# Sorted experts: the first product computed in turned form from weights copied to a fixed place

## Chip, cores, metric

One NeuronCore of one Trainium2 chip runs the whole program. The metric is the device time of one execution in microseconds; the time of the kernel before is the median of 3 runs. All data is float32 in the part that changes.

## The reference

A four-layer model over 2,048 tokens (64 x 32) of width 256. Each layer has a cross attention, a self attention and a feed-forward sublayer. The change touches the feed-forward sublayers of the third and the fourth layer only, two mixtures of experts (called l2f and l3f in the kernel):

```python
# l2f: shared expert and 8 routed ones, hidden width 512, SwiGLU, two experts per token
shared = (silu(x @ sw1) * (x @ sw3)) @ sw2
logits = x @ router.T + bias;  rw, sel = top_k(logits, 2);  rw = softmax(rw)
eo = silu(x @ w1[e]) * (x @ w3[e])           # per expert e
moe = sum_e cw[e] * (eo @ w2[e])
out = moe + shared
# l3f: shared expert as above (width 512, SwiGLU); 8 routed experts of width 256
h = gelu(x @ ew1[e]);  y = h @ ew2[e]        # one first product only
# gates: sigmoid of the router's product, two experts per token
```

## The kernel before

The program is one straight sequence of twelve sublayers; `sorted_experts_ffn` builds the ninth, l2f, and the twelfth, l3f. Each engine has a program of its own (`@block.tensor`, `@block.scalar`, `@block.vector`, ...), written out by Python loops, and they meet at semaphores alone. What stands behind a waiting instruction on its engine waits too.

Tokens are scattered into memory by expert, so that every expert owns blocks of 128 rows; 39 routed blocks (`ROUTED_BLOCKS`) hold all 4,096 choices. With the 16 blocks of the shared expert that makes N = 55 blocks. Their order is 7 shared ones (FIRST = 7), the 39 routed ones, and 9 shared ones (`trailing`). Which expert a routed block belongs to is known on the chip only: the engine loads the number from `expert_i` into a register (`value_load`) and addresses the weights with it. The weights of all 8 experts lie in the on-chip memory: `wr.up` (first product; for SwiGLU a gate half and an up half, "ups"), `wr.down` (second product), and `ws.up`, `ws.down` for the shared expert.

One block n goes through these steps, with C = 2 halves of the 256 features:

- `turn_rows(n)`, PE: two 128x128 transposes of the rows into `ps_x`; `keep_rowsT(n)`, ACT, copies them to `xsT`.
- `up(n)`, PE: the first product. The rows (`xsT`) are the weights that the array holds, the expert's weights stream past, 512 columns wide (256 in l3f's routed blocks), into `ps_g` and for SwiGLU `ps_u`. The result has tokens on the partitions.
- `activate(n)`, ACT: Silu or Gelu of `ps_g` into `hidden`; `gate_hidden(n)`, DVE: times `ps_u`, for SwiGLU only.
- `turn_hidden(n)`, PE: four (two) transposes of `hidden` into `ps_h`; `keep_hiddenT(n)`, DVE, copies them to `hiddenT`.
- `down(n)`, PE: the second product, with `hiddenT` held and `wr.down` streaming, into `ps_d`; `keep_y(n)`, DVE, takes it out, to `y` (routed) or added to x (shared).

For routed blocks DVE also does `name_home` and `dump_empty` (one column each), POOL sends `y` to memory, and SP fetches the rows of the block four further on. The order on PE is written by hand:

```python
at[n] = expert_of_block(n)
up(n, at[n])
if n:
    turn_hidden(n - 1)
if n + 1 < N:
    turn_rows(n + 1)
if n > 1:
    down(n - 2, at[n - 2])
```

`up(n)` waits until block n-1 has left `ps_g` and `ps_u` (`hidden_ready`), `down` until `ps_d` is free (`y_ready`); there is one of each. In the first four blocks DVE also works through routing tables (`best_two`, `positions`, `block_table`, `block_rows`, `empty_slots`), one short instruction after another. In the last ones it adds the routed results to x (`combine`).

## Time and profile before

| | us |
|---|---|
| median of 3 runs (lowest, highest) | 3397.52 (3393.85, 3400.02) |
| the profiled execution's own time | 3404.03 |
| its span, first to last instruction | 3402.2 |
| l2f, from its first `up` to its last `down` | 2316.6 to 2642.9 of the span |
| l3f, the same | 3213.1 to 3398.0 of the span |

Times in the trace are microseconds from the start of the span. PE is the matrix engine, PEld its loading of the held operand, which can run beside a product. A float32 matrix product in the code stands in the trace as two passes, each with a load of its own; a transpose is one pass. DVE, ACT, POOL and SP are the vector, scalar, general and DMA-issuing engines; a q behind a name means its instruction queue.

### The profile page before, as it was taken

The numbers are of one execution on the slowest core, as the hardware profiler recorded it, in microseconds if no ns is written. First come the engines' busy times: TensorE is split into PE (matmuls) and PEld (weight loads), VectorE is DVE, ScalarE is ACT, GpSimd is POOL, SyncE is SP. The second block draws the span as 40 slices with busy tenths as digits, with TensorE's granted clock in tenths as the row PEclk, the third lists the DMA queues.
The fourth block names the chain that finished last, engine by engine and source line by source line (L and its number), as shares of the span: only waits on it lengthen the run. The fifth ranks groups of instructions, "written<-read, shape, count | busy, mean of one in ns | idle before, by whom it ended". The sixth has DMA issues, their size and how long they took to land. (4 is left out here: it accounts for less than half of the span.)

```text
span 3402.2 us, 105709 instructions
## 1 busy us (share of the span) xinstructions
PE 3212.0 (94%) x39150; PEld 2578.8 (76%) x39150; DVE 2261.8 (66%) x7473; ACT 1460.8 (43%) x4214; POOL 1051.6 (31%) x1684
## 2 busy tenths in 40 slices
PE   8979899999997999999999999889999999998899
PEld 6758787788776888888778778776666787877676
DVE  3766325777757888888847777775334577777655
ACT  2335335666633333333336656552111455555432
POOL 0114112333343444444523333344111111114441
PEclk8999899999988999999999999898999999999799
DMA  5654331112202000000011111006111111110333
GB/s 205 211 180 173 114 113 60 59 56 71 66 32 116 2 2 2 2 2 2 2 43 42 49 45 59 2 17 241 47 45 68 36 40 40 43 42 2 99 104 113
DMA packets 145873, 225.27 MB, mean 66 GB/s; under 512 B 14216, under 2 KB 121480, under 8 KB 143816
## 3 DMA queue, kind: packets, MB, share of 16 engines
q1 hardware_dynamic: 138816, 203.16, 18.5%
q0 software_dynamic: 6816, 18.69, 1.5%
q8 instruction: 177, 2.90, 0.3%
q14 instruction: 64, 0.52, 0.1%
HBM read 201.03 MB, written 38.74 MB: 70 GB/s over the span
## 5 line engine op out<-in xcount | busy, mean ns | idle before, releaser
L3398 POOL TENSOR_TENSOR l1fu_second_weighed<-l1fu_second,l1fu_parts 128x256 bf16<-128x256 bf16 x384 | 275.2, 744 | 339.0 <-DVE l1fu_second L3646 335.6
L3450 PEld LDWEIGHTS l1fu_ps_u<-l1f_xnT_all,l1f_key_in 128*128 128x128 f32 x2048 | 249.8, 193 | 7.7 <-issue 1.5
L3450 PE MATMUL l1fu_ps_u<-l1f_xnT_all,l1f_key_in 128*128 (+1 forms) x2048 | 251.4, 277 | 0.0
L3519 ACT COPY l1fu_plane<-l1fu_ps_p 128x512 f32<-128x512 f32 x128 | 74.9, 585 | 260.8 <-PE l1fu_ps_p L3440 260.8
L3641 DVE TENSOR_TENSOR l1fu_first<-l1fu_index,l1fu_counted 128x1024 bf16<-128x1024 bf16 x128 | 165.2, 1291 | 17.3 <-PE l1fu_ps_p L3440 15.1
L3461 PE MATMUL l1fu_ps_y<-l1f_key_out,l1fu_units_rest 128*128 128x256 f32 x704 | 171.5, 388 | 1.6 <-DVE l1fu_units_rest L3654 1.6
L3461 PEld LDWEIGHTS l1fu_ps_y<-l1f_key_out,l1fu_units_rest 128*128 128x128 f32 x704 | 127.7, 190 | 21.9 <-issue 2.9
L3440 PE MATMUL l1fu_ps_p<-l1fu_second_weighed,l1fu_first 64*128 64x32 bf16 x6144 | 114.5, 192 | 22.9 <-POOL l1fu_second_weighed L3398 14.9
L1073 ACT ACTIVATE l1x_scores<-l1x_scores,l1x_minus_big 128x257 f32<-128x257 f32 x256 | 129.1, 516 | 12.0 <-DVE l1x_minus_big L1159 10.4
L1073 ACT ACTIVATE l2x_scores<-l2x_scores,l2x_minus_big 128x257 f32<-128x257 f32 x256 | 129.1, 516 | 12.0 <-DVE l2x_minus_big L1159 10.4
L1073 ACT ACTIVATE l3x_scores<-l3x_scores,l3x_minus_big 128x257 f32<-128x257 f32 x256 | 128.6, 505 | 10.8 <-DVE l3x_minus_big L1159 9.7
L3440 PEld LDWEIGHTS l1fu_ps_p<-l1fu_second_weighed,l1fu_first 64*128 64x128 bf16 x6144 | 99.7, 96 | 41.1 <-issue 28.2
L3109 DVE TENSOR_TENSOR l2f_hidden<-l2f_hidden,l2f_ps_u 128x512 f32<-128x512 f32 x55 | 37.8, 687 | 138.5 <-PE l2f_ps_u L2851 138.5
L893 PE MATMUL l1x_ps_s<-l1x_ctx_sb,weights 128*128 128x256 f32 x480 | 113.6, 379 | 0.0
L893 PE MATMUL l3x_ps_s<-l3x_ctx_sb,weights 128*128 128x256 f32 x480 | 113.6, 379 | 0.0
L893 PE MATMUL l2x_ps_s<-l2x_ctx_sb,weights 128*128 128x256 f32 x480 | 113.5, 379 | 0.0
L903 PE MATMUL l3x_ps_kv<-weights,l3x_ctx_sb 128*128 128x256 f32 x480 | 113.5, 379 | 0.0
L903 PE MATMUL l1x_ps_kv<-weights,l1x_ctx_sb 128*128 128x256 f32 x480 | 113.5, 379 | 0.0
L903 PE MATMUL l2x_ps_kv<-weights,l2x_ctx_sb 128*128 128x256 f32 x480 | 113.5, 379 | 0.0
L2934 ACT ACTIVATE l2f_hidden<-l2f_ps_g 128x512 f32<-128x512 f32 x55 | 32.8, 597 | 165.6 <-PE l2f_ps_g L2851 165.6
L1152 DVE CUSTOM_DVE_ANT_0 l1x_scores<-l1x_ps_s,l1x_bias 128x257 f32<-128x257 f32 x256 | 93.5, 421 | 14.1 <-PE l1x_ps_s L921 13.8
L1152 DVE CUSTOM_DVE_ANT_0 l2x_scores<-l2x_ps_s,l2x_bias 128x257 f32<-128x257 f32 x256 | 93.6, 422 | 14.0 <-PE l2x_ps_s L921 13.8
(759 smaller groups left out, 8653.1 us busy)
## 6 DMA issues: line engine op xcount, KB each, us to landing
rows_by_expert<-in_zeros_dram SPq DMA_DIRECT2D x1, 17544.0 KB
l0x_ctxT<-in_ctx_T_dram SPq DMA_DIRECT2D x32, 514.0 KB, 5.1
l0x_ctx_rows<-in_ctx_dram SPq DMA_DIRECT2D x64, 256.0 KB, 3.3
l0f_w<-in_L_ffn_w_dram SPq DMA_DIRECT2D x16, 1024.0 KB, 5.1
l1x_ctx_sb<-in_ctx_T_dram SPq DMA_DIRECT2D x60, 256.0 KB, 3.2
l2x_ctx_sb<-in_ctx_T_dram SPq DMA_DIRECT2D x60, 256.0 KB, 3.0
l3x_ctx_sb<-in_ctx_T_dram SPq DMA_DIRECT2D x60, 256.0 KB, 2.7
l1x_mask_raw<-in_mask_int_dram SPq DMA_DIRECT2D x16, 514.0 KB, 4.2
```

The lines of the kernel that those rows point to most:

```text
L893: last = nc.tensor.matmul(dst[:, oc, :], wt["k"][:, c, oc * P:oc * P + P], context_of(at)[:, c, :], start=(c == 0), stop=(c == C - 1))
L903: last = nc.tensor.matmul(dst[:, kc, :], context_of(at)[:, c, kc * P:kc * P + P], wt["v"][:, c, :], start=(c == 0), stop=(c == C - 1))
L1073: last = nc.scalar.activation(scores[:, b, r, :], scores[:, b, r, :], ACT.Exp, bias=minus_big[:, b, r:r + 1], accum_out=rsum[:, b, r:r + 1])
L1152: last = nc.vector.tensor_tensor_reduce(scores[:, b, r], ps_s[:, r, 0:KEYS], bias[:, b] if mask else bias[:], 1.0, MASKED, ALU.add, ALU.ma ...
L2934: nc.scalar.activation(rows, ps_g[:, 0:w.hidden], ACT.Silu).then_inc(s["activated"], 1)
L3109: nc.vector.tensor_tensor(hidden[:, n % 2, 0:w.hidden], hidden[:, n % 2, 0:w.hidden], ps_u[:, 0:w.hidden], ALU.mult).then_inc(s["hidden_re ...
L3398: last = nc.gpsimd.tensor_tensor(second_weighed[:, k % 2, part], second[:, k % 2], parts[:, 1 - par, part, TC * k:TC * k + TC].unsqueeze(2 ...
L3440: last = nc.tensor.matmul(ps_p[:, half, :, token], first[rows, k % 2, token, :], second_weighed[rows, k % 2, part, token, :], start=(part ...
L3450: last = nc.tensor.matmul(ps_u[:, k % 2, j, :], key_in[:, c, JS * k + j, :], xnT_all[:, c, bass.ts(tile, P)], start=(c == 0), stop=(c == C ...
L3461: last = nc.tensor.matmul(ps_y, units[par][k][:, j, :], key_out[:, JS * k + j, :], start=(k + j == 0), stop=(k == K - 1 and j == JS - 1))
L3519: nc.scalar.copy(plane[:, par].rearrange("p j (h n) -> p h j n", h=2)[:, :, :, TC * k:TC * k + TC], ps_p).then_inc(s["plane_kept"], 1)
L3641: nc.vector.tensor_tensor(first[:, k % 2], index[:, par, TC * k:TC * k + TC].unsqueeze(2).broadcast_to([P, TC, P]), counted[:].unsqueeze(1 ...
```

## The change

The first product is computed the other way round. `up(n)` now holds 128x128 pieces of the expert's weights and streams the 128 rows of `xsT`, so that the result comes out with hidden units on the partitions, which is the form that `down` holds. `turn_hidden`, `ps_h`, `keep_hiddenT` and `hiddenT` are gone. The pieces of a routed block's weights are first copied to a tile at a fixed address, `placed_up`, since `up` would otherwise load its held operand through a register: for SwiGLU (l2f) DVE does it in two halves, in front of and behind `gate_hidden` of the block before, into a single buffer; in l3f ACT does it behind `keep_rowsT`, two blocks ahead, into two buffers. `down(n - 1)` takes the place of `down(n - 2)`: the pipeline is a block shorter.

```diff
-            def up(n, at):
+            def up(n):
                 w = weights_of(n)
+                b = order[n][1]
+                weights = placed_up[:, b % halves] if is_routed(n) else ws.up[:, 0]
...
                 for a, dst in enumerate((ps_g, ps_u)[:w.ups]):
-                    for c in range(C):
-                        last = nc.tensor.matmul(dst[:, 0:w.hidden], xsT[:, n % 2, c, :],
-                                                w.up[:, at, a, c, :].rearrange("p e n -> p (e n)"),
-                                                start=(c == 0), stop=(c == C - 1))
+                    if is_routed(n):
+                        pe.wait_ge(s["gates_placed" if a == 0 else "ups_placed"], b + 1)
+                    for hc in range(w.hidden // P):
+                        units = slice(hc * P, hc * P + P)
+                        for c in range(C):
+                            last = nc.tensor.matmul(dst[:, units], weights[:, a, c, units], xsT[:, n % 2, c, :],
+                                                    start=(c == 0), stop=(c == C - 1))
                     last.then_inc(s["gate_up_ready" if a == 0 else "up_ready"], 1)
...
-                up(n, at[n])
-                if n:
-                    turn_hidden(n - 1)
+                up(n)
                 if n + 1 < N:
                     turn_rows(n + 1)
-                if n > 1:
-                    down(n - 2, at[n - 2])
+                if n:
+                    down(n - 1, at[n - 1])
...
+            def place_gates(b):
+
+                if b == 0:
+                    act.wait_ge(s["experts_ready"], 1)
+                    act.wait_ge(wr.loaded, wr.all_loaded)
+                after(act, s["gate_up_ready"], FIRST + b - 1 if b > 1 else 0)
+                at = bass.ds(act.value_load(expert_i[0:1, b:b + 1], min_val=0, max_val=E - 1), 1)
+                nc.scalar.copy(placed_up[:, b % 2, 0].rearrange("p c n -> p (c n)"),
+                               wr.up[:, at, 0].rearrange("p e c n -> p (e c n)")).then_inc(s["gates_placed"], 1)
...
                 activate(n)
                 if n + 1 < N:
                     keep_rowsT(n + 1)
+                if not wr.swiglu and 0 <= n + 2 - FIRST < RB:
+                    place_gates(n + 2 - FIRST)
...
+            def place_half(b, a):
+
+                at = bass.ds(dve.value_load(expert_i[0:1, b:b + 1], min_val=0, max_val=E - 1), 1) if a == 0 else placing
+                nc.vector.tensor_copy(placed_up[:, 0, a].rearrange("p c n -> p (c n)"),
+                                      wr.up[:, at, a].rearrange("p e c n -> p (e c n)")).then_inc(
+                                          s["gates_placed" if a == 0 else "ups_placed"], 1)
+                return at
...
-            def keep_hiddenT(n):
-                w = weights_of(n)
-                dve.wait_ge(s["hidden_turned"], n + 1)
-                after(dve, s["down_ready"], n - 1)
-                nc.vector.tensor_copy(hiddenT[:, n % 2, 0:w.hidden // P].rearrange("p h n -> p (h n)"),
-                                      ps_h[:, 0:w.hidden]).then_inc(s["hiddenT_ready"], 1)
...
             for n in range(N):
+                placing_next = wr.swiglu and 0 <= n + 1 - FIRST < RB
+                if placing_next:
+                    b = n + 1 - FIRST
+                    if b == 0:
+                        dve.wait_ge(s["experts_ready"], 1)
+                        dve.wait_ge(wr.loaded, wr.all_loaded)
+                    else:
+                        dve.wait_ge(s["gate_up_ready"], n + 1)
+                    placing = place_half(b, 0)
                 gate_hidden(n)
+                if placing_next:
+                    if b:
+                        dve.wait_ge(s["up_ready"], swiglu_blocks(n + 1))
+                    place_half(b, 1)
                 if is_routed(n):
                     name_home(order[n][1])
                 if n:
-                    keep_hiddenT(n - 1)
-                if n > 1:
-                    keep_y(n - 2, merged_by(n))
+                    keep_y(n - 1, merged_by(n))
```

What stands in a row on each engine changes as follows; the number in front of an operation is its line in its own kernel, and an ISA or REGISTER_ALU row is work with the register that holds the expert.

On PE, one routed block of l2f from the loading of its expert's number on, before:

```order
L2840 TENSOR_LOAD l2f_expert_i
L2840 ISA x2
L2851 ISA
L2851 MATMUL l2f_ps_g<-l2fr_w_up,l2f_xsT 128x512
L2851 ISA
L2851 MATMUL l2f_ps_g<-l2fr_w_up,l2f_xsT 128x512
L2851 ISA
L2851 MATMUL l2f_ps_u<-l2fr_w_up,l2f_xsT 128x512
L2851 ISA
L2851 MATMUL l2f_ps_u<-l2fr_w_up,l2f_xsT 128x512
L2861 MATMUL l2f_ps_h<-const,l2f_hidden 128x128 x4
L2829 MATMUL l2f_ps_x<-const,l2f_xs 128x128 x2
```

and of the change, to the first of its four second products:

```order
L2841 TENSOR_LOAD l2f_expert_i
L2841 ISA x2
L2858 MATMUL l2f_ps_g<-l2f_xsT,l2f_placed_up 128x128 x8
L2858 MATMUL l2f_ps_u<-l2f_xsT,l2f_placed_up 128x128 x8
L2830 MATMUL l2f_ps_x<-const,l2f_xs 128x128 x2
L2868 ISA
L2868 MATMUL l2f_ps_d<-l2fr_w_down,l2f_hidden 128x256
```

Four wide products became sixteen narrow ones, the four transposes of `hidden` are gone, and the second product reads `hidden` itself.

On DVE, one routed block of l2f, before:

```order
L3109 TENSOR_TENSOR l2f_hidden<-l2f_hidden,l2f_ps_u 128x512
L3093 SCALAR_TENSOR_TENSOR l2f_home<-l2f_xs,l2f_expert_of 128x1
L3116 COPY l2f_hiddenT<-l2f_ps_h 128x512
L3128 COPY l2f_y<-l2f_ps_d 128x256
L3101 SCALAR_TENSOR_TENSOR l2f_home_u<-l2f_home,l2f_filled,l2f_dump 128x1
```

and of the change:

```order
L3112 TENSOR_LOAD l2f_expert_i
L3112 ISA x2
L3113 ISA
L3113 COPY l2f_placed_up<-l2fr_w_up 128x1024
L3124 TENSOR_TENSOR l2f_hidden<-l2f_hidden,l2f_ps_u 128x512
L3113 ISA
L3113 COPY l2f_placed_up<-l2fr_w_up 128x1024
L3099 SCALAR_TENSOR_TENSOR l2f_home<-l2f_xs,l2f_expert_of 128x1
L3135 COPY l2f_y<-l2f_ps_d 128x256
L3107 SCALAR_TENSOR_TENSOR l2f_home_u<-l2f_home,l2f_filled,l2f_dump 128x1
```

The copy of 512 columns from `ps_h` left; a register load and two copies of 1,024 columns from one place of the on-chip memory to another came, one of them ahead of the gating.

On ACT, two routed blocks of l3f, before and then one block of the change:

```order
L2936 ACTIVATE l3f_hidden<-l3f_ps_g 128x256
L2924 COPY l3f_xsT<-l3f_ps_x 128x256
L2936 ACTIVATE l3f_hidden<-l3f_ps_g 128x256
L2924 COPY l3f_xsT<-l3f_ps_x 128x256
```

```order
L2930 ACTIVATE l3f_hidden<-l3f_ps_g 128x256
L2918 COPY l3f_xsT<-l3f_ps_x 128x256
L2945 TENSOR_LOAD l3f_expert_i
L2945 ISA x2
L2946 ISA
L2946 COPY l3f_placed_up<-l3fr_w_up 128x512
```

A register load and a copy of 512 columns stand behind the copy of the turned rows, in front of the next block's Gelu.

## Rows read from the trace of the kernel before

**Rows 1.** The page's first part: busy time of each engine.

```profile
PE 3212.0 (94%) x39150; PEld 2578.8 (76%) x39150; DVE 2261.8 (66%) x7473; ACT 1460.8 (43%) x4214; POOL 1051.6 (31%) x1684
```

**Rows 2.** Windows: stretch, length, busy of PE PEld DVE ACT POOL, clock, DMA.

```profile
2358.00:2600.00 242.00, 242.00 (x913) 151.50 (x912) 80.63 (x202) 40.33 (x83) 37.39 (x39) 1.00 0.13 41
...
3255.00:3354.00 99.00, 99.00 (x523) 82.61 (x522) 47.20 (x164) 33.91 (x84) 36.87 (x39) 1.00 0.32 99
```

**Rows 3.** Timeline of a routed block of l2f: start, length, what, [idle before].

```profile
2449.95 1.89 PE L2870 MATMUL l2f_ps_d<-l2fr_w_down,l2f_hiddenT 128*128 x8
...
2451.68 1.88 PE L2851 MATMUL l2f_ps_g<-l2fr_w_up,l2f_xsT 128*128 x4
...
2453.40 1.88 PE L2851 MATMUL l2f_ps_u<-l2fr_w_up,l2f_xsT 128*128 x4
...
2455.11 0.60 PE L2861 MATMUL l2f_ps_h<-const,l2f_hidden 128*128 128x128 f32 x4
...
2455.39 0.69 DVE L3109 TENSOR_TENSOR l2f_hidden<-l2f_hidden,l2f_ps_u 128x512 f32<-128x512 f32 x1 [2.95 <-PE l2f_ps_u L2851]
...
2455.55 0.38 PE L2829 MATMUL l2f_ps_x<-const,l2f_xs 128*128 128x128 f32 x2
...
2457.50 1.88 PE L2851 MATMUL l2f_ps_g<-l2fr_w_up,l2f_xsT 128*128 x4
```

**Rows 4.** Timeline of a routed block of l3f.

```profile
3262.37 1.03 PE L2851 MATMUL l3f_ps_g<-l3fr_w_up,l3f_xsT 128*128 x4
...
3263.43 0.38 ACT L2936 ACTIVATE l3f_hidden<-l3f_ps_g 128x256 f32<-128x256 f32 x1 [2.22 <-PE l3f_ps_g L2851]
3263.45 0.38 PE L2829 MATMUL l3f_ps_x<-const,l3f_xs 128*128 128x128 f32 x2
...
3263.87 0.37 ACT L2924 COPY l3f_xsT<-l3f_ps_x 128x256 f32<-128x256 f32 x1
3264.37 0.78 PEld L2851 LDWEIGHTS l3f_ps_g<-l3fr_w_up,l3f_xsT 128*128 128x128 f32 x4
...
3264.53 1.03 PE L2851 MATMUL l3f_ps_g<-l3fr_w_up,l3f_xsT 128*128 x4
```

**Rows 5.** Line 3450, 128-column float32 products of the second layer's feed-forward, and one group's timeline.

```profile
L3450 PEld LDWEIGHTS l1fu_ps_u<-l1f_xnT_all,l1f_key_in x2048: 186/192/338, 1053.4 to 1675.9; 128*128 128x128 f32 x187
L3450 PE MATMUL l1fu_ps_u<-l1f_xnT_all,l1f_key_in x2048: 272/275/422, 1053.8 to 1676.0; 128*128 x140, 128*128 128x128 f32 x47
...
1302.71 1.95 PE L3450 MATMUL l1fu_ps_u<-l1f_xnT_all,l1f_key_in 128*128 x16
```

**Rows 6.** Timeline: places of l2f and l3f where PE idles.

```profile
2327.33 0.41 PE L2809 MATMUL l2f_ps_r<-l2f_chosen_in,const 128*128 128x32 f32 x2 [0.32 <-DVE l2f_earlier_in L3000]
...
2341.07 1.10 PE L2851 MATMUL l2f_ps_g<-l2fs_w_up,l2f_xsT 128*128 128x512 f32 x2 [1.11 <-DVE l2f_hidden L3109]
...
2638.39 1.97 PE L2870 MATMUL l2f_ps_d<-l2fs_w_down,l2f_hiddenT 128*128 128x256 f32 x8 [0.17 <-DVE x_sb L3124]
2640.97 1.96 PE L2870 MATMUL l2f_ps_d<-l2fs_w_down,l2f_hiddenT 128*128 128x256 f32 x8 [0.61 <-DVE x_sb L3124]
...
3224.88 0.41 PE L2809 MATMUL l3f_ps_r<-l3f_chosen_in,const 128*128 128x32 f32 x2 [0.79 <-DVE l3f_earlier_in L3000]
```

**Rows 7.** By line or tile, min/median/max ns: register loads and the nearest copies.

```profile
L2840 PEldq FUSED_REGOPS  x78: 151/151/173, 2356.6 to 3339.5; - x78
L2840 PEldq SEQ_ASSERT  x78: 18/18/28, 2356.8 to 3339.7; - x78
L2840 PEldq TENSOR_LOAD <-l2f_expert_i x39: 296/301/494, 2356.0 to 2575.6; - x39
...
L3116 DVE COPY l3f_hiddenT<-l3f_ps_h x55: 417/425/692, 3225.4 to 3394.3; 128x256 f32<-128x256 f32 x39, 128x512 f32<-128x512 f32 x16
...
L2074 DVE TENSOR_SCALAR l0x_e<-l0x_e x16: 274/294/296, 69.6 to 232.1; 128x256 f32<-128x256 f32 x16
...
L3519 ACT COPY l1fu_plane<-l1fu_ps_p x128: 580/585/587, 1079.5 to 1707.3; 128x512 f32<-128x512 f32 x128
```

More of the change, by code:

```diff
@@ L2645, in sorted_experts_ffn @@
             chosen_ready ranked positions_ready experts_ready blocks_ready dump_ready scattered
-            turned xsT_ready gate_up_ready up_ready activated hidden_ready hidden_turned hiddenT_ready
+            turned xsT_ready gate_up_ready up_ready activated gates_placed ups_placed hidden_ready
             down_ready y_ready home_named home_ready first_added combined x_stored""")
@@ L2664, in sorted_experts_ffn @@
         xsT = sb("xsT", [P, 2, C, P])
-        hidden = sb("hidden", [P, 2, HMAX])
-        hiddenT = sb("hiddenT", [P, 2, HMAX // P, P])
+        hidden = sb("hidden", [P, 2, HMAX // P, P])
+        halves = 1 if wr.swiglu else 2
+        placed_up = sb("placed_up", [P, halves, wr.ups, C, wr.hidden])
         y = sb("y", [P, RING, D])
@@ L2849, in up @@
                 for a, dst in enumerate((ps_g, ps_u)[:w.ups]):
-                    for c in range(C):
-                        last = nc.tensor.matmul(dst[:, 0:w.hidden], xsT[:, n % 2, c, :],
-                                                w.up[:, at, a, c, :].rearrange("p e n -> p (e n)"),
-                                                start=(c == 0), stop=(c == C - 1))
-                    last.then_inc(s["gate_up_ready" if a == 0 else "up_ready"], 1)
-            def turn_hidden(n):
-                pe.wait_ge(s["hidden_ready"], n + 1)
-                after(pe, s["hiddenT_ready"], n)
-                for hc in range(weights_of(n).hidden // P):
-                    last = nc.tensor.transpose(ps_h[:, hc * P:hc * P + P], hidden[:, n % 2, hc * P:hc * P + P], ident)
-                last.then_inc(s["hidden_turned"], 1)
+                    if is_routed(n):
[5 more added lines that the diff above has]
+                                                    start=(c == 0), stop=(c == C - 1))
+                    last.then_inc(s["gate_up_ready" if a == 0 else "up_ready"], 1)
             def down(n, at):
@@ L2866, in down @@
                 HC = w.hidden // P
-                pe.wait_ge(s["hiddenT_ready"], n + 1)
+                pe.wait_ge(s["hidden_ready"], n + 1)
                 after(pe, s["y_ready"], n)
                 for hc in range(HC):
-                    last = nc.tensor.matmul(ps_d[:, 0:D], hiddenT[:, n % 2, hc, :],
+                    last = nc.tensor.matmul(ps_d[:, 0:D], hidden[:, n % 2, hc, :],
                                             w.down[:, at, hc, :].rearrange("p e n -> p (e n)"),
@@ L2888, in _ @@
                 at[n] = expert_of_block(n)
-                up(n, at[n])
-                if n:
-                    turn_hidden(n - 1)
+                up(n)
                 if n + 1 < N:
                     turn_rows(n + 1)
-                if n > 1:
-                    down(n - 2, at[n - 2])
+                if n:
+                    down(n - 1, at[n - 1])
                 if n < 2:
                     ranks(n + 2)
-            turn_hidden(N - 1)
-            down(N - 2, at[N - 2])
             down(N - 1, at[N - 1])
@@ L2929, in activate @@
                 act.wait_ge(s["gate_up_ready"], n + 1)
-                after(act, s["hidden_turned"], n - 1)
-                rows = hidden[:, n % 2, 0:w.hidden]
+                after(act, s["down_ready"], n - 1)
+                rows = hidden[:, n % 2].rearrange("p h n -> p (h n)")[:, 0:w.hidden]
                 if w.swiglu:
@@ L3108, in gate_hidden @@
                     dve.wait_ge(s["up_ready"], swiglu_blocks(n + 1))
-                    nc.vector.tensor_tensor(hidden[:, n % 2, 0:w.hidden], hidden[:, n % 2, 0:w.hidden],
-                                            ps_u[:, 0:w.hidden], ALU.mult).then_inc(s["hidden_ready"], 1)
-            def keep_hiddenT(n):
-                w = weights_of(n)
-                dve.wait_ge(s["hidden_turned"], n + 1)
-                after(dve, s["down_ready"], n - 1)
-                nc.vector.tensor_copy(hiddenT[:, n % 2, 0:w.hidden // P].rearrange("p h n -> p (h n)"),
-                                      ps_h[:, 0:w.hidden]).then_inc(s["hiddenT_ready"], 1)
+                    units = hidden[:, n % 2].rearrange("p h n -> p (h n)")[:, 0:w.hidden]
+                    nc.vector.tensor_tensor(units, units, ps_u[:, 0:w.hidden], ALU.mult).then_inc(s["hidden_ready"], 1)
             def keep_y(n, merged):
@@ L3178, in _ @@
                     combine(i, n)
-            keep_hiddenT(N - 1)
-            keep_y(N - 2, NT)
             keep_y(N - 1, NT)
```

4 lines of the change are left out of this document (2 added, 2 removed).

## Prediction

> **What bounds the kernel now.** The page's first part says that PE is busy for 94% of the span and everything else much less [rows 1], so I read PE first, stage by stage. [...]
>
> [...] In l2f, `ps_g` starts at 2451.68 and again at 2457.50: a block takes 5.82 us [rows 3]. In it `up` takes 1.72 for each half (2451.68 to 2453.40, four passes of 0.43), the four transposes of `hidden` 0.44 (2455.11 to 2455.55), those of the rows 0.22, and `down` 1.73 (2449.95 to 2451.68): together 5.83, with nothing left over. A routed block of l3f takes 2.16 (3262.37 to 3264.53) [rows 4]: four passes of 256 columns for each product at 1.73 / 8 = 0.216 [rows 3], two transposes of each kind at 0.109, sum 2.16.
>
> **The new first product.** It streams the same columns (2 x 16 passes of 128 instead of 8 of 512), but loads 32 pieces instead of 8, each taking some 0.19 us. Whether those hide is what decides the change. The second layer's feed-forward already runs this form: loads last 192 ns in the median there, and still 16 passes fit in 1.95 us, of which the last is 0.275 long, so the spacing is (1.95 - 0.275) / 15 = 0.1117 us [rows 5]. The wide form pays 0.43 / 4 = 0.1074 per 128 columns. So the loads are hidden but for 4%.
>
> An l2f block, and every shared block, gets 32 x 0.1117 = 3.574 in place of 3.436, which is +0.138, and loses 0.437 of transposes: -0.299, and so 5.52. A routed block of l3f gets 8 x 0.1117 = 0.894 in place of 0.864, +0.030, and loses 0.218: -0.188, and so 1.975. For the pass I take 0.1117; the bounds are 0.109, a transpose's spacing [rows 3], and 0.1117 with one pass per group of 16 starting a pass late (+0.11 per half), if the semaphore in front of `ps_u` holds up the early load of its first piece.
>
> [...]
>
> **What the removed and added work hides behind.** Let S be the start of `up(n)` in l2f. The next `up` wants to start at S + 5.52. A group's last result is seen by ACT 0.04 after its end and by DVE 0.11 after it: `ps_u` ends at 2453.40 + 1.88 = 2455.28, the gating starts at 2455.39 [rows 3].
>
> DVE, l2f. The gate half is done at S + 1.79, visible at S + 2.0. Then the register load: from its start to the end of the check some 0.8 us, by the first starts 2356.0, 2356.6 and 2356.8 [rows 7]. The copy of 1,024 columns is not in this trace. From above: 425 ns for 256 and at most 692 for 512 out of PSUM are 158 fixed and 1.04 per column, which makes 1.23 us; from below: 294 ns for 256 from on-chip memory in L2074 [rows 7] is 0.53 per column over the same fixed part, 0.70 us. I take 0.7, since L2074 is also f32, one source, memory to memory. So the gates are placed at S + 3.5 (4.0 at worst), wanted at S + 5.52. The gating becomes possible at S + 3.574 + 0.163 + 0.11 = 3.85 and ends at 4.53 (4.7), wanted at about S + 5.4. The ups are placed at 5.3 (5.9), wanted at S + 5.52 + 1.79 = 7.3. Then `name_home`, `keep_y` at S + 5.8, right behind its `down`, `dump_empty`, and DVE is free by 6.5, before the next wait at 7.5. Everything is covered by PE, by 0.7 to 0.9 us at the tightest place, the gating; beyond that each microsecond of lateness per block costs 39 us. Price: nothing. The removed `keep_hiddenT` gives nothing either. What is behind the new wait of DVE is `name_home`, for which SP's fetch of the rows four blocks on waits; it comes some 0.8 us later, of four blocks of time.
>
> ACT and PE, l3f: this loop is tight. Let U be the end of `up(n)` (the last pass's start + 0.112). Gelu starts at U + 0.2; `turn_rows` of the next block fills U to U + 0.22, visible at 0.42 (now: ends at 3263.83, the copy starts at 3263.87). That copy stands behind the 0.38 of Gelu and so starts at 0.5 to 0.6, and ends at 0.87 to 0.97. Now, PE's load follows the end of this copy by 3264.37 - 3264.24 = 0.13, and the product follows the load by 0.16, exactly when the engine gets free [rows 4]. So `up` could start at 1.16 to 1.26 if both latencies hold in full, against the U + 0.22 + 0.86 = 1.08 that PE wants. Part of them is register work in front of the wide product, which goes; I put the loss at 0.02 us per block, with 0 and 0.18 as bounds. ACT's own row is then the new load and copy: 512 columns cost 0.585 [rows 7], so placing ends at about U + 0.6 + 0.8 + 0.6 = 2.0 when the sequencer runs ahead, and at 2.3 when the load waits until the row copy is done; the next Gelu wants 1.975 + 0.2 = 2.18. Bounds 0 and 0.12. I take 1.995 per block, -0.17.
>
> **First and last blocks.** In block 3 of l2f PE waits 1.11 us for DVE's chain of table steps (idle in front of 2341.07), and l3f has the same chain; it is unchanged, so this block keeps its length and the 0.30 is not gained there. In block 1 PE idles 0.32 (l2f) and 0.79 (l3f) in front of `ranks`, where `down(0)` will now stand: gained. Of the two waits for `x_sb` at the end the smaller, 0.17, falls away with one block of depth, while the other, 0.61, stays [rows 6].
>
> **The sum.** l2f: 55 x -0.299 = -16.4; +0.30 - 0.32 - 0.17 = -0.2; together -16.6. l3f: 16 shared blocks x -0.299 = -4.8; +0.30 - 0.79 - 0.17 = -0.7; 39 x -0.17 = -6.6; together -12.1. All: -28.7 us. Against the profiled execution's own 3404.03 (span 3402.2 and 1.8 around it) that is 3375.3; that execution was 6.5 above the median, so against the median 3397.52 I get 3368.8, 0.84% less.
>
> **Rivals.**
> - *l3f does not gain, or loses.* The copy of the turned rows, Gelu and the placing are late by the upper bounds: 0.18 + 0.12, so a period of 2.0 to 2.27 instead of 1.995, 0 to +11 us on the sum above (0.28 x 39). For it: PE has no slack before that load now, and two transposes that stood between `up` and `turn_rows` are gone. Against: 0.13 + 0.16 holds work that goes. The time is 3373 to 3380.
> - *Slower: placing on DVE sets the pace of l2f.* The copy takes much longer than rows tell, for instance because POOL's sends and DVE contend for the memory. DVE's work in a block is 0.8 for the load, 2c for the two copies, 0.69 for the gating [rows 3] 0.42 for `keep_y` (256 columns [rows 7]) and some 0.4 for the two single columns, 2.3 + 2c. It passes PE's 5.52 at c = 1.6; the rest of the change gains 17.1, so all is eaten up when the block takes 5.82 + 17.1 / 39 = 6.26, at c = 2.0, three times the 0.7 taken. At c = 2.5 the block takes 7.33: (7.33 - 5.82) x 39 - 17.1 = +42, so 3440. For it: no such copy runs in these stages now. Against: two bounds from rows, both below 1.3.
> - *Loads not hidden.* If each pass lasted as long as its load, 0.192, an l2f or shared block would gain 32 x 0.08 = 2.6 us, and an l3f routed one 0.64: 71 x 2.6 + 39 x 0.64 = +210, so 3580. Against it stand 2,048 passes of line 3450 [rows 5]. [...]
> - *Every group's first pass late* (the upper bound of the pass): +0.22 per l2f and shared block, +0.11 per l3f routed block, +20: 3389. Groups that follow a busy PE show nothing of it.
>
> **How the numbers follow.** As forecast (3365 to 3373): 0.62. l3f not gaining (3373 to 3380): 0.21. First passes late or another loss of most of the gain (3384 to 3397): 0.07. Slower by DVE: 0.06, by loads: 0.02. More than forecast, down to 3360: 0.02. The range 3362 to 3383 takes the first two and the run-to-run spread of some 3 us. What a measurement can tell from no change is about 0.2%, 6.8 us: faster 0.87, same 0.05, slower 0.08.
>
> **What would show it.** Starts of `ps_g` 5.52 apart in l2f and 1.98 to 2.0 in l3f's routed blocks; passes 0.112 apart; no row of PE waiting for `placed_up`; DVE's copy at 0.7 us; block 3 still 7.1 long. Wrong it is if PE's rows in l2f name DVE as releaser, or passes stand at 0.19 or more apart, or l3f's `ps_g` waits for `xsT` by over 0.1 us a block.

## The result: 1% faster, just below the forecast range

| | us |
|---|---|
| changed kernel, median of 4 runs (lowest, highest) | 3360.57 (3352.42, 3366.85) |
| kernel before, median of 4 runs | 3395.68 (3388.64, 3400.02) |
| ratio, 95% interval | 0.9898 [0.9873, 0.9923] |
| the profiled execution's own time, its span | 3364.06, 3362.3 |

The kernel got 35.1 us faster in these medians. A second comparison (below) gave 31.9. The forecast was 28.7, a ratio of 0.9916, inside the interval; the time of 3368.8 was 8.2 too high (1.8 of it because the kernel before has a lower median here than the 3397.52 that the forecast started from), and the lower end of the range, 3362, was missed by 1.4. The prediction had given "More than forecast, down to 3360" a chance of 0.02.

The profile after. First the page's first part, then two windows (columns as in [rows 2]) in the routed blocks of l2f and of l3f:

```profile
PE 3176.4 (94%) x40648; PEld 2689.8 (80%) x40648; DVE 2253.6 (67%) x7441; ACT 1482.0 (44%) x4253; POOL 1051.4 (31%) x1684
```

```profile
2356.00:2600.00 244.00, 244.00 (x1861) 234.92 (x1861) 113.73 (x254) 42.95 (x89) 37.24 (x39) 1.00 0.18 58
...
3253.00:3352.00 99.00, 99.00 (x727) 91.84 (x726) 39.86 (x126) 42.21 (x97) 27.81 (x30) 1.00 0.43 132
```

PE is as full as before at the full granted clock of 1.00 (before, it was busy for 242.00 of 242.00 us and for 99.00 of 99.00 [rows 2]), with twice the instructions, and its loads now fill 96% of the l2f window (63% in [rows 2]). So a routed block's time is the sum of its PE passes in both kernels, and the gain is not a wait that went: PE has less to do. The timeline of a routed block of l2f, where [rows 3] stood before:

```profile
2452.30 0.38 PE L2830 MATMUL l2f_ps_x<-const,l2f_xs 128*128 128x128 f32 x2
...
2452.52 1.89 PE L2868 MATMUL l2f_ps_d<-l2fr_w_down,l2f_hidden 128*128 x8
2452.57 0.69 DVE L3124 TENSOR_TENSOR l2f_hidden<-l2f_hidden,l2f_ps_u 128x512 f32<-128x512 f32 x1 [0.44 <-PE l2f_ps_u L2858]
...
2453.18 0.69 DVE L3113 COPY l2f_placed_up<-l2fr_w_up 128x1024 f32 x1
...
2454.25 1.95 PE L2858 MATMUL l2f_ps_g<-l2f_xsT,l2f_placed_up 128*128 128x128 f32 x16
2454.45 0.42 DVE L3135 COPY l2f_y<-l2f_ps_d 128x256 f32<-128x256 f32 x1 [0.46 <-PE l2f_ps_d L2868]
...
2456.03 1.95 PE L2858 MATMUL l2f_ps_u<-l2f_xsT,l2f_placed_up 128*128 128x128 f32 x16
...
2456.97 0.69 DVE L3113 COPY l2f_placed_up<-l2fr_w_up 128x1024 f32 x1 [1.97 <-PE l2f_ps_g L2858]
2457.71 0.25 PEld L2830 LDWEIGHTS l2f_ps_x<-const,l2f_xs 128*128 128x128 f32 x2
2457.82 0.38 PE L2830 MATMUL l2f_ps_x<-const,l2f_xs 128*128 128x128 f32 x2
```

`ps_x` to `ps_x` is 2457.82 - 2452.30 = 5.52 (5.82 before). The two products take 3.57 together (2454.25 to 2456.03 to 2457.82), 0.14 more than the two wide ones, and the 0.44 of transposes is gone. DVE's two copies take 0.69; the second ends at 2453.87, and `ps_u`, which needs it, starts at 2456.03. l3f's routed blocks in PE's timeline, where [rows 4] stood:

```profile
3262.59 1.13 PE L2858 MATMUL l3f_ps_g<-l3f_xsT,l3f_placed_up 128*128 128x128 f32 x8
3263.56 0.38 PE L2830 MATMUL l3f_ps_x<-const,l3f_xs 128*128 128x128 f32 x2
3263.78 1.03 PE L2868 MATMUL l3f_ps_d<-l3fr_w_down,l3f_hidden 128*128 x4
3264.64 1.05 PE L2858 MATMUL l3f_ps_g<-l3f_xsT,l3f_placed_up 128*128 128x128 f32 x8
3265.53 0.38 PE L2830 MATMUL l3f_ps_x<-const,l3f_xs 128*128 128x128 f32 x2
3265.75 1.03 PE L2868 MATMUL l3f_ps_d<-l3fr_w_down,l3f_hidden 128*128 x4
3266.62 0.62 PE L2858 MATMUL l3f_ps_g<-l3f_xsT,l3f_placed_up 128*128 128x128 f32 x4
```

Blocks of 2.05 and 1.98 follow each other; the mean over 34 of them is 2.004. In the longer ones the first product's second pass starts late: at 3262.78, 0.18 behind the first in place of 0.11 (the group is 1.13 long in place of 1.05). The waits between 3228 and 3306, which are the 39 routed blocks, say for what (us in total, times, longest):

```profile
ACT l3f_placed_up L2946 <- issue: 7.6, 36, 0.5
PEld l3f_ps_g L2858 <- ACT l3f_xsT L2918: 3.5, 19, 0.2
```

19 times the load waits for ACT's copy of the turned rows, 0.18 us on average and up to 0.2; the longest blocks are only 0.08 above 1.975, so the products still under way hide most of it: `ps_d`, whose last pass starts at 3262.38 and is 0.38 long, runs on to 3262.76. Over the 39 blocks these waits are 3.5 / 39 = 0.09 us a block, just under the 0.1 that the prediction named as a sign of being wrong.

**Where the time went.** In the table a block's length goes from one start of `ps_g` to the next; "first" is blocks 0 to 6, "rest" is from block 54's `ps_g` to the end of the sublayer. A sublayer's length goes from the first to the last record that writes one of its tiles; the 26.5 us ahead of block 0 are the same in all four columns and have no row.

| us | l2f before | after | l3f before | after |
|---|---|---|---|---|
| first seven blocks | 42.01 | 42.67 | 43.02 | 41.87 |
| the 39 from block 7 on | 226.88 | 215.21 | 86.41 | 78.94 |
| the 8 from block 46 on | 46.54 | 44.15 | 44.60 | 43.38 |
| rest | 10.91 | 8.04 | 10.91 | 8.04 |
| whole sublayer | 352.8 | 336.6 | 211.4 | 198.7 |

The two sublayers gain 16.3 + 12.7 = 29.0 (the sums of the four parts). Block 0 runs in part at the lower level of the granted clock and differs from execution to execution: in l2f it took 6.1 us at a granted clock of 0.76 in this profile of the kernel before, and 6.8 to 7.1 at 0.65 to 0.68 in four others, which is why the first row of l2f shows a loss here. The other ten, whose code is the same, went from 2810.5 to 2799.6, and their time at the lower level, a granted clock of 0.50, from 164 to 152 us.

### The profile page after: what moved, and what is told of

The parts are those of the page before. It is cut to its first block and busy times, and to the rows that moved or that the text cites. A ratio compares the mean times of both kernels' runs of the same rounds, so it can differ in the third digit from the quotient of the medians.

```text
span 3362.3 us, 108615 instructions
## 1 busy us (share of the span) xinstructions
PE 3176.4 (94%) x40648; PEld 2689.8 (80%) x40648; DVE 2253.6 (67%) x7441; ACT 1482.0 (44%) x4253; POOL 1051.4 (31%) x1684
## 5 line engine op out<-in xcount | busy, mean ns | idle before, releaser
L1073 ACT ACTIVATE l1x_scores<-l1x_scores,l1x_minus_big 128x257 f32<-128x257 f32 x256 | 129.1, 516 | 12.1 <-DVE l1x_minus_big L1159 10.4
L3113 DVE COPY l2f_placed_up<-l2fr_w_up 128x1024 f32 x78 | 53.8, 690 | 76.2 <-PE l2f_ps_g L2858 72.7
```

The costliest lines, as they stand in the source:

```text
L1073: last = nc.scalar.activation(scores[:, b, r, :], scores[:, b, r, :], ACT.Exp, bias=minus_big[:, b, r:r + 1], accum_out=rsum[:, b, r:r + 1])
```

## Experiments

Edits are against the changed kernel. The kernel before was timed beside them on the same chip each time; the first four runs share its 27 runs, median 3393.86 (3379.59 to 3410.83). Where no ratio is given a kernel was timed once, and its trace is what is read.

**1. Both kernels again, unchanged.** They widen the comparison.

> The kernel before, unchanged, as a control. Theory A (the two changed sublayers gained 29.0 us, as worked out; the rest of the measured 35.1 comes from sublayers that are the same in both kernels, whose share of half-clock time differs from execution to execution): ratio to itself 1.000, l2f and l3f again 352.8 and 211.4 us long in its trace, but the sum of the other ten sublayers off the 2810.5 us of the first profile by some us either way. Theory B (the change itself speeds the other sublayers up): the other ten take 2810 again within 2 us.

> The changed kernel, unchanged, with more rounds. Theory A: 29 us less in the median (ratio 0.9915, and 0.990 to 0.993 with the spread), l2f and l3f 336.5 and 198.7 us long within 1 us, the other ten sublayers anywhere in the range that the kernel before covers. Theory B: 35 us or more less (ratio 0.9898 or below), the other ten sublayers again at about 2800 us, 10 below the kernel before.

The kernel before against itself: ratio 1.0001 [0.998, 1.0022]. The changed one: 3364.49, 0.9906 [0.9883, 0.9929], so 31.9 us. l2f and l3f took 336.3 and 198.6. The ten other sublayers took 2809.6 and 2798.5, both within 1.1 of the first pair: on this point the traces came out as theory B says, while the time, 0.9906, lies in the range of theory A (its interval holds both). Experiment 8 goes on with it.

**2. The change in one sublayer at a time**, the other keeping its old function (here for `only_l2f`):

```diff
-        sorted_experts_ffn(core, "l3f", ("L3_ffn_router", "L3_ffn_router_bias", "sigmoid"),
+        sorted_experts_ffn_before(core, "l3f", ("L3_ffn_router", "L3_ffn_router_bias", "sigmoid"),
```

> The change in l2f alone; l3f stands as before. By the terms of the prediction l2f is 16.6 us shorter (336.3), l3f is 211.4 as before, total -16.6 us, ratio 0.9951. Under theory B the other ten sublayers are shorter too and the total is -22 us or more.

> The change in l3f alone; l2f stands as before. By the terms of the prediction l3f is 12.1 us shorter (199.3; the first profile of the change had 198.7), l2f is 352.8 as before, total -12.1 us, ratio 0.9964. Under theory B the total is below that by several us, or the ten others gain only here or only with l2f changed.

l2f alone: 0.9949 [0.993, 0.9968], 17.3 us; l3f alone: 0.9962 [0.9942, 0.9981], 12.9 us. In the traces l2f is 336.3 and l3f 199.5, the same as when both are changed, and the other one is as before (212.2 and 352.9). The parts add: 30.2. By the time, l2f alone is nearer to the 16.6 of theory A than to the 22 of B, but the ten other sublayers took 2796.5 and 2796.7.

**3. DVE's copies doubled and tripled** (l2f; the same data written again; the edit for three times):

```diff
+                for r in range(2):
+                    nc.vector.tensor_copy(placed_up[:, 0, a].rearrange("p c n -> p (c n)"),
+                                          wr.up[:, at, a].rearrange("p e c n -> p (e c n)")).then_inc(copied, 1)
+                    dve.wait_ge(copied, (2 * b + a) * 2 + r + 1)
```

> Each placing copy on DVE in l2f is done twice, one after the other. DVE's work per block is 2.3 + 2c with c = 1.45 now: 5.2 us, still under PE's 5.52. If the cover is as the prediction worked out, a routed block of l2f stays at 5.52 to 5.6 us. Rival: the gating, which stands behind the gate copy, has less cover than 0.7 us, and the block grows by most of the added 0.75 (6.1 or more).

> Each placing copy three times, c = 2.25: DVE's work is 6.8 us per block and passes PE's. The prediction's rival (DVE sets the pace, 2.3 + 2c) expects blocks of 6.7 to 6.9 us in l2f, 46 to 54 us more than the change, slower than the kernel before by some 20. If only the gating's place counted, 5.52 + some 0.4.

Doubled, l2f stays at 336.2 us and its blocks at 5.52 (the program took 3365.39): 1.4 us more of DVE work per block cost nothing. Tripled, blocks take 5.73 on average, not the 6.7 to 6.9 expected, and l2f 344.7; the program took 3377.15 (3400.51 for the kernel before). DVE's timeline of one block:

```profile
2403.74 1.42 DVE L3115 COPY l2f_placed_up<-l2fr_w_up 128x1024 f32 x2 [0.31 <-issue]
2405.19 0.69 DVE L3118 COPY l2f_placed_up<-l2fr_w_up 128x1024 f32 x1
2405.80 0.68 DVE L3129 TENSOR_TENSOR l2f_hidden<-l2f_hidden,l2f_ps_u 128x512 f32<-128x512 f32 x1
2406.40 1.41 DVE L3115 COPY l2f_placed_up<-l2fr_w_up 128x1024 f32 x2
2407.85 0.69 DVE L3118 COPY l2f_placed_up<-l2fr_w_up 128x1024 f32 x1
2408.46 0.21 DVE L3100 SCALAR_TENSOR_TENSOR l2f_home<-l2f_xs,l2f_expert_of 128x1 f32<-128x1 f32 x1
2408.59 0.42 DVE L3140 COPY l2f_y<-l2f_ps_d 128x256 f32<-128x256 f32 x1
2408.92 0.21 DVE L3108 SCALAR_TENSOR_TENSOR l2f_home_u<-l2f_home,l2f_filled,l2f_dump 128x1 uint32<-128x1 f32 x1
2409.44 0.69 DVE L3115 COPY l2f_placed_up<-l2fr_w_up 128x1024 f32 x1 [0.31 <-issue]
```

Here DVE sets the pace: 5.70 from first copy to first copy. Three copies take 2.06 (2403.74 to 2405.80, 2406.40 to 2408.46), so the rest is 5.70 - 4.12 = 1.58, not the 2.3 of the prediction. An instruction starts some 0.08 before the one ahead of it ends (2405.80 against 2405.88), and the register load, which starts at 2408.7, falls under `keep_y` and `dump_empty` but for 0.31. DVE's own limit is then 1.58 + 2c: c would have to reach 1.97 to pass 5.52.

**4. What holds a pass.** The first product streams the 128 rows as two times 64, each with its own load, so twice the loads and the same columns:

```diff
-                        for c in range(C):
-                            last = nc.tensor.matmul(dst[:, units], weights[:, a, c, units], xsT[:, n % 2, c, :],
-                                                    start=(c == 0), stop=(c == C - 1))
+                        for half in range(2):
+                            rows = slice(64 * half, 64 * half + 64)
+                            cols = slice(hc * P + 64 * half, hc * P + 64 * half + 64)
+                            for c in range(C):
+                                last = nc.tensor.matmul(dst[:, cols], weights[:, a, c, units],
+                                                        xsT[:, n % 2, c, rows], start=(c == 0), stop=(c == C - 1))
```

> In the first product the 128 rows stream in two groups of 64, with the same piece of weights loaded for each: twice the passes of half the columns. If a pass of 128 columns at 0.112 us is held by its load (and not by its columns, 0.107), a pass of 64 columns costs 0.112 too or a little less: l2f's up 7.1 us, a block 9.1, and the kernel 71 x 3.57 + 39 x 0.89 = 288 us slower than the change. If the load hides fully at any width, a pass costs 0.054 to 0.06 and nothing changes by more than 30 us.

3670.6 us, some 306 above the changed kernel; l2f blocks of 9.05, l3f's routed ones of 2.82. From PE's timeline of l2f:

```profile
2457.01 3.68 PE L2861 MATMUL l2f_ps_g<-l2f_xsT,l2f_placed_up 128*128 128x64 f32 x32
2460.53 1.73 PE L2861 MATMUL l2f_ps_u<-l2f_xsT,l2f_placed_up 128*128 128x64 f32 x14
```

A pass of 64 columns costs (2460.53 - 2457.01) / 32 = 0.110, one of 128 costs 3.57 / 32 = 0.1116. Half the columns buy nothing. Either the load sets the pace, or any pass costs 0.11 at least. Three rows of the first sublayer, in the trace of the kernel before and at a granted clock of 1.00, tell these apart (a length runs from the first start to the last end of a group, so the spacing of its passes is the length less one pass, divided by the count less one):

```profile
19.82 2.37 PE L1727 MATMUL l0x_bank<-weights 128*128 128x1 f32 x20
54.60 0.68 PE L1791 MATMUL l0x_bank<-l0x_g,l0x_ctx_sel 128*64 128x32 f32 x16
57.16 0.60 PE L1727 MATMUL l0x_bank<-l0x_xnT,l0x_vectors 128*1 128x128 f32 x4
```

With one pass being 0.25, 0.22 and 0.27 long, the spacings are (2.37 - 0.25) / 19 = 0.112, (0.68 - 0.22) / 15 = 0.03 and (0.60 - 0.27) / 3 = 0.11. A single column streamed behind a load of 128 columns costs 0.112 too; with 64 loaded and 32 streamed, which the code sends by turns to two halves of the partitions, a pass costs 0.03, so 0.11 is no floor for every pass; and 128 columns streamed behind a load of one cost 0.11. So here a load of 128 columns costs as much as streaming 128 columns, 0.11, and a pass that has both takes 0.1116: the two run side by side. Of the passes with a load of 128, those that stream 1 or 64 columns (0.112 and 0.110) go at the pace of the load, though a load's own record is 192 ns long. At the lower level of the granted clock passes stand further apart: in the first block of l2f in `rows_in_halves`, at a granted clock of 0.50, those of 64 columns by 6.85 / 32 = 0.214 (2306.54 to 2313.39).

**5. The turned product without what it saves.** The hidden units are still turned, into a bank that nobody reads:

```diff
+            def turn_for_nothing(n):
+                pe.wait_ge(s["hidden_ready"], n + 1)
+                for hc in range(weights_of(n).hidden // P):
+                    nc.tensor.transpose(ps_h[:, hc * P:hc * P + P], hidden[:, n % 2, hc, :], ident)
...
                 up(n)
+                if n:
+                    turn_for_nothing(n - 1)
```

> The change, with the four (two) transposes of hidden still done by PE, into a bank that nothing reads. It tells the two terms of a block apart. By the prediction they cost 0.109 us each: l2f's block 5.96, l3f's routed one 2.21 us; l2f 336.3 + 55 x 0.437 = 360.3, l3f 198.7 + 16 x 0.437 + 39 x 0.218 = 214.2 us, both above the kernel before (352.8 and 211.4), by the 4% that narrow passes cost. Rival: the turned product costs nothing by itself, and the blocks come out at the old 5.82 and 2.17.

3402.56 us (median of the kernel before, timed with it, 3398.09). Blocks of 5.96 and 2.19, against 5.82 and 2.17 before; l2f 359.3, l3f 212.3 (360.3 and 214.2 were expected, and 2.21 for the short block). PE's timeline:

```profile
2450.48 1.95 PE L2858 MATMUL l2f_ps_u<-l2f_xsT,l2f_placed_up 128*128 128x128 f32 x16
2452.26 0.60 PE L2865 MATMUL l2f_ps_h<-const,l2f_hidden 128*128 128x128 f32 x4
2452.70 0.38 PE L2830 MATMUL l2f_ps_x<-const,l2f_xs 128*128 128x128 f32 x2
```

By itself the turned form costs 0.14 per l2f block, as costed (+0.138), and 0.02 to 0.03 per routed block of l3f (+0.030 costed). Inside a block the whole gain is the transposes that it makes unneeded, 0.44 in l2f.

**6. The pipeline a block longer again, in l3f** (`down(n - 2)`, three buffers of `hidden`):

```diff
-                if n:
-                    down(n - 1, at[n - 1])
+                if n >= LAG:
+                    down(n - LAG, at[n - LAG])
```

> In l3f alone the second product stays two blocks behind, as before the change, with three buffers for hidden. If the gain is the passes alone, routed blocks of l3f stay at 2.00 us and shared ones at 5.52; only block 1 idles again in front of ranks (0.3 to 0.8 us) and the end keeps both waits (0.2): l3f 199.7 instead of 198.7. Rival: the shorter pipeline itself saves time in each block, and blocks grow by 0.05 us or more.

> The kernel with the longer pipeline in l3f once more. Its first profile had l3f at 202.5 us, of which 1.6 came from passes at half the clock in block 2, behind 1.3 us of idle PE in block 1. If the idle time brings that on, block 2 is again 7.2 us long; if it was chance, 5.6 us.

Of these two runs of the same kernel (3383.34 and 3365.02 us), l3f took 202.5 in the first, where block 2 ran in part at the lower clock level (7.22 in place of 5.59, a granted clock of 0.76 over it in place of 1.00), and 201.0 in the second, against 198.7. The idle time ahead of block 2 was there both times (1.32 and 1.08 us), so in these two runs it does not by itself bring the lower clock on. Routed blocks stayed at 2.00 in both. PE's timeline of the second at the end of l3f:

```profile
3351.72 1.89 PE L2870 MATMUL l3f_ps_d<-l3fs_w_down,l3f_hidden 128*128 128x256 f32 x8
3354.22 1.97 PE L2870 MATMUL l3f_ps_d<-l3fs_w_down,l3f_hidden 128*128 128x256 f32 x8 [0.61 <-DVE x_sb L3134]
3356.79 1.97 PE L2870 MATMUL l3f_ps_d<-l3fs_w_down,l3f_hidden 128*128 128x256 f32 x8 [0.61 <-DVE x_sb L3134]
```

Two second products wait here for the single `ps_d`; with the shorter pipeline one does. Ahead of them, PE's timeline of block 1, in `longer_again` and then in the changed kernel:

```profile
3194.40 0.38 PE L2832 MATMUL l3f_ps_x<-const,l3f_xn_all 128*128 128x128 f32 x2
3195.86 0.41 PE L2812 MATMUL l3f_ps_r<-l3f_chosen_in,const 128*128 128x32 f32 x2 [1.08 <-DVE l3f_earlier_in L3009]
```

```profile
3195.77 0.38 PE L2830 MATMUL l3f_ps_x<-const,l3f_xn_all 128*128 128x128 f32 x2
3195.99 1.89 PE L2868 MATMUL l3f_ps_d<-l3fs_w_down,l3f_hidden 128*128 128x256 f32 x8
3197.72 0.30 PE L2810 MATMUL l3f_ps_r<-l3f_chosen_in,const 128*128 128x32 f32 x2
```

The shorter pipeline itself is worth 2.3 us here (201.0 - 198.7), where 1.0 was expected. The second product that leaves the tail does not vanish, it moves to block 1, and two idle stretches go: in block 1 the 3195.86 - 3194.62 = 1.24 between the transposes (0.22 from 3194.40) and `ps_r`, and at the end one `x_sb` wait, which costs 3356.79 - 3354.22 - 1.73 = 0.84. Together 2.1 of the 2.3.

**7. A version that is shorter in both sublayers.** `better` copies the next rows ahead of the activation on ACT (l3f's routed blocks), gives `down` two banks in turn, and spreads DVE's table steps over blocks 2 to 4 in place of 2 and 3. `better_two_banks` also lets l3f's routed first products alternate between `ps_g` and `ps_u`, since ACT's new order makes `hidden_ready` later:

```diff
-        ps_d, ps_r = ps("ps_d", [P, 512]), ps("ps_r", [P, 512])
+        ps_ds, ps_r = ps("ps_d", [P, 2, 512]), ps("ps_r", [P, 512])
...
+                if rows_first:
+                    keep_rowsT(n + 1)
...
+                if n == 4:
+                    empty_slots()
...
-                after(pe, s["hidden_ready"], n)
-                for a, dst in enumerate((ps_g, ps_u)[:w.ups]):
+                after(pe, s["hidden_ready"], n - 1 if alternates(n) and alternates(n - 1) else n)
+                for a, dst in enumerate([first_bank(n)] if alternates(n) else (ps_g, ps_u)[:w.ups]):
```

> The change and three edits of its leftovers. DVE's table steps are spread over blocks 2 to 4 instead of 2 and 3: block 3 of each sublayer falls from 7.1 and 7.2 to 5.6 us, -3.1 in all. ACT copies the turned rows ahead of Gelu in l3f's routed blocks: 1.975 us instead of a mean of 2.00, -1.0. A second buffer for the second product's result takes the bank that was freed: the last wait goes, -0.8 in each. l2f 334.2, l3f 195.8 us; in all -4.9 against the change (ratio to the kernel before 0.9892). Rival for the table steps: block_table alone (3.6 us) still holds up block 3 by half a microsecond.

> This is the kernel `better` with one more edit: in l3f the routed blocks' first products alternate between two pairs of accumulators, so that the product of one half no longer waits for the activation of the half before, which the rows' copy now stands ahead of. The theory that the 2.14 us of a routed l3f block in `better` come from the single pair of accumulators gives 1.975 us a block, l3f at 196 us (202.4 in `better`, 198.7 in the changed kernel) and l2f unchanged at 334 us; together some 5 us below the changed kernel, a ratio to the kernel before near 0.989. The rival, that the rows' copy ahead of the activation makes ScalarE itself late (its copies, activation and rows in a chain), leaves the blocks at 2.1 us or more and l3f at 202 us, and the ratio at 0.990 to 0.991.

`better`: 3364.36, 0.9906 [0.9883, 0.993]; l2f 334.2, l3f 202.4. Block 3 fell from 7.11 to 5.52 and the rest from 8.04 to 7.19, as meant, but l3f's routed blocks grew to 2.14 where 1.975 was expected (l3f 195.8). Its waits between 3253 and 3299, and then a line of PE's timeline in l2f:

```profile
PEld l3f_ps_g L2859 <- ACT l3f_xsT L2919: 6.3, 21, 0.3
```

```profile
2347.47 0.44 PE L2831 MATMUL l2f_ps_x<-const,l2f_xs 128*128 128x128 f32 x2 [0.18 <-DMA l2f_xs<-rows_by_expert]
```

The first row names the copy of the rows, which had ended 0.4 earlier: the wait is the one for the activation now behind it. That was an inference until `better_two_banks`, which removes just this wait: routed blocks of 1.975 (3260.39 to 3262.36 in its PE timeline), l3f 195.7, l2f 334.1, and no wait of PE left among its rows of 3240 to 3299.

```profile
3260.39 1.05 PE L2865 MATMUL l3f_ps_g<-l3f_xsT,l3f_placed_up 128*128 128x128 f32 x8
...
3262.36 1.05 PE L2865 MATMUL l3f_ps_u<-l3f_xsT,l3f_placed_up 128*128 128x128 f32 x8
```

It took 3360.47, ratio 0.9892 [0.9858, 0.9926]. Its 5.5 us over the change are shown by the lengths of the two sublayers (529.7 against 535.3); the medians of the timed runs can't tell the two apart. The row of l2f is a new wait: the first routed blocks' rows land later, which takes back 0.2 to 0.4 us in block 6.

**8. The ten sublayers that were not touched.** Both profiles of the kernel before had them at 2810 us, nearly all of changed kernels at 2797 to 2803. Three more of before and one of after:

> The kernel before, unchanged, profiled once more, for the ten sublayers whose code the change does not touch. Both profiles of it so far give 2810 us for these ten, ten of the twelve profiles of changed kernels 2797 to 2803. If that is the chance of the granted clock, profiles of the kernel before fall anywhere in 2796 to 2815 us, and their first sublayer, which lies ahead of everything that was changed, anywhere in 225 to 237 us. If the change shortens other sublayers too, the kernel before stays at 2809 us or more.

> The same once more: by chance of the granted clock the ten unchanged sublayers take anywhere in 2796 to 2815 us; by an effect of the change on them the kernel before stays at 2809 us or more.

> The same once more: by chance 2796 to 2815 us for the ten unchanged sublayers, by an effect of the change on them 2809 us or more in the kernel before.

> The changed kernel, profiled once more: l2f 336.4 and l3f 198.7 us by either theory; the ten unchanged sublayers 2796 to 2815 us by chance of the granted clock, 2796 to 2803 us if the change shortens them.

The ten took 2798.0, 2810.3 and 2809.4 in the kernel before, 2802.9 in the changed one (l2f 336.3, l3f 200.0). By the expectations' terms one of the three new profiles of before, 2798.0, speaks for chance; the other two fit either theory. Over all profiles four of five of before lie at 2809 or more and one of thirteen of the changed kernels, so the sample leans the other way without settling it. The first sublayer carries most of it: 232.8 us on average in before and 228.9 in the changed kernels, against 2574.7 (2568.5 to 2577.0) and 2572.4 (2564.7 to 2578.3) for the nine others. Its window in `before_third`, and then in `again_after`:

```profile
0.00:229.00 229.00, 203.06 (x1828) 151.70 (x1828) 140.66 (x417) 70.91 (x262) 22.50 (x52) 0.96 0.61 203
```

```profile
0.00:229.00 229.00, 198.21 (x1828) 148.56 (x1828) 142.63 (x421) 71.07 (x262) 23.15 (x53) 0.98 0.62 204
```

The same instructions get a granted clock of 0.96 or 0.98, and the sublayer takes 229.4 or 225.5 us. `longer_pipeline_l3f` and `better_two_banks`, changed kernels both, had 236.9 and 235.0. No engine does anything there that the change touches. Between 20 and 70 us the granted clock was 0.76, 0.76, 0.83, 0.83 and 0.93 in the five profiles of before, and all of 0.76, 0.83, 0.90 and 0.93 occur among the changed kernels as well: `longer_pipeline_l3f` and `better_two_banks` have the 0.76 of the first profile of before. Where it was 0.76 the sublayer took 233.8 to 236.9, where it was 0.93 it took 225.5 to 226.8 (232.9 in `before_fifth`). So the same code has both lengths in either kernel, and the length goes with the granted clock; what sets the clock there is not shown.

The timed runs say the same of the whole program. Of the 65 timed runs of before whose granted clock is on record, the eleven with 0.964 to 0.966 took 3399.3 to 3411.3 us, the six with 0.972 to 0.974 took 3379.6 to 3389.2. At the same granted clock of 0.968, eleven runs of before have a median of 3395.7 and six of the changed kernel 3365.6: 30.1 us. Two of the four changed runs of the first comparison, 3352.42 and 3357.09, had a clock of 0.971, the highest of the changed kernel's eleven. A straight line of time against the time at the lower level, through all 65 and the changed kernel's 11, puts the change at an estimated 31.9 us at equal clock, with a 95% interval of some 2 either way.

## Why the prediction was right or wrong

- **The pass**, 0.1117 from [rows 5]: 3.57 / 32 = 0.1116 measured, 0.11 for half the columns too. Right, and the rival of unhidden loads (0.192 a pass, 3580) is refuted: 128 columns cost 4% more than a quarter of the 0.43 of 512.
- **The l2f block**, 5.82 - 0.299 = 5.52: measured 5.52, routed and shared; its two halves (+0.138 and -0.437) were separated by `turns_kept`. l2f as a whole -16.3 against -16.6 (-17.2 by the means of five profiles and three).
- **The ends.** The forecast took +0.30 in block 3, -0.32 in block 1, and -0.17 at the end, and a share of -0.299 for every other block. Block 3 stayed at 7.1 as said. The rest shrank by 2.87, where -0.47 was counted (one second product left the tail), and the first blocks gained less or lost, since that product now stands among them. Only the sum was about right. The waits were read from the idle column, which starts at the modelled end of a pass; by the starts they are longer (in l3f's block 1 0.95 in place of 0.79, by the rows at 3223.71 and 3224.88 of the profile before; at the end 0.84 in place of 0.61, experiment 6).
- **DVE's copy** at 0.7 us: 0.691. The bounds were 0.70, just above the measured value, and 1.23. 1,024 columns within the on-chip memory took 0.691, where 512 out of the accumulators took up to 0.692 [rows 7]. That POOL's sends and DVE contend for the memory, which a rival gave as a possible reason for a longer copy, no run shows: the 78 copies of the changed kernel took 0.685 to 0.696 each.
- **DVE's pace**, "2.3 + 2c": the constant is 1.6, since instructions overlap by some 0.08 and the register load hides but for 0.31 (experiment 3). It cost the forecast nothing, but the place where DVE takes over was put 0.4 us per copy too early.
- **l3f**, 1.995 a routed block: 2.004 measured, so a loss of 0.029 where 0.02 was taken; the rival of l3f not gaining did not come. The copy of the rows is late in half of the blocks and never costs one more than 0.08, where 0.18 was the bound. All of l3f -12.7 against -12.1. That both sublayers came out so close owes something to luck: block 0 of each differs by 1 us and more from profile to profile.
- **First passes late** (+20): no row shows it in l2f.
- **The failed step** is the last one, how the range follows: "The range 3362 to 3383 takes the first two and the run-to-run spread of some 3 us." The two sublayers gave 29.0 against the 28.7 forecast, but the unchanged rest moved by 10.9 in the profiled pair, 27 runs of one kernel spread over 3379.6 to 3410.8 (standard deviation 7.5), and the medians of before alone went from 3391.8 to 3398.1 from one comparison to the next. So the step that failed is the term for chance: 3 us, read from three runs that happened to lie within 6, and nothing at all for the sublayers that stay as they are. By the 7.5, the median of four runs has an estimated standard error of 4.7; a forecast of 3369 with some 5 us of chance on each of the two medians needed a lower end near 3357. The upper end, set by the rivals, had room.
- **What stays open.** With the means of five profiles of before and three of after, the two sublayers give 564.9 - 535.5 = 29.4. The timed gains exceed what the traces give their sublayers by 5.2 us for the first comparison (0.0102 x 3395.68 = 34.6), 2.5 for the second (31.9), 0.8 for l2f alone, 0.3 for l3f alone. Each lies inside its own interval. At equal granted clock 31.9 - 29.4 = 2.5 are left of it, about as much as the estimate's own interval. Whether an effect of some 2 us on the untouched sublayers is real, and by what way, these runs don't settle.

## What to carry over

In this kernel float32 products of 128 columns against 128-column loads ran at nearly the pace of wide ones (0.1116 us a pass against 0.1074 per 128 columns), so the order of the operands could be chosen by which form the next product needs: four transposes were 7.5% of an l2f block's time (0.437 of 5.82), and the narrow form cost a third of that back (0.138). Sum such a change by passes and expect the ends of the pipeline to move between places. In a kernel whose unchanged part drifts by 10 us, widen the range by that, judge steps by the lengths of the changed stages, and compare timed runs at the same granted clock.

## What the runs showed of the hardware

- A float32 product of the code stands in the trace as two passes, each with a load of its own, and a transpose as one: in a routed block of l3f before, `up` is two products in the code and four MATMUL and four LDWEIGHTS rows in the trace, and the two transposes of the rows are two rows [rows 4]. Loads run beside products: in the kernel before they took 151.50 us of 242.00 in which PE was busy throughout [rows 2], in the changed one 234.92 of 244.00.
- What stands behind a waiting instruction on its engine waits too: in `better` a Gelu of l3f whose product had ended at 3259.89 started at 3260.42, behind the copy of the rows, which had waited 0.81 for `ps_x`.
- At the full granted clock a pass takes 0.11 us whether it streams 1, 64 or 128 columns, when each has a float32 load of 128 columns, and also with 128 columns streamed behind a load of one; 0.1074 per 128 columns when 512 stream [rows 3]. With 64 loaded and 32 streamed it takes 0.03. At a granted clock of 0.50 it takes 0.214 with 64 streamed.
- On DVE an instruction started some 0.08 us before the one ahead ended (2405.80 against 2405.88 in `placed_three_times`), and a copy of 1,024 float32 elements per partition within the on-chip memory took 0.691 us; ACT took 0.619 for 512 (medians of 78 and 39 in the changed kernel).
- The first sublayer, the same code in every kernel here, took 225.5 to 236.9 us, with a granted clock of 0.95 to 0.98 in its window. Over the whole program, runs of the kernel before with a granted clock of 0.964 to 0.966 took 3399.3 to 3411.3 us, those with 0.972 to 0.974 took 3379.6 to 3389.2.
